# Each Laplacian row cut in two around the low halves of the mixing, and later transposes in the gate projection

## The edit

A Laplacian row becomes `laplacian_terms` (the horizontal sum, its edges, the product with the factor) and `laplacian_sums` (three scalar_tensor_tensor operations that end in `du`). In VectorE's order the two low halves that followed a row now stand between its two parts. On TensorE the four groups of transposes of `du` and the four of logits stand two to four tiles later in projection G.

```diff
                     def between_g(tt, m):
                         if (b - 2).exists():
-                            if (tt, m) in ((0, 3), (1, 1), (2, 0), (2, 2)):
-                                du_transpose(b - 2, ((0, 3), (1, 1), (2, 0), (2, 2)).index((tt, m)))
-                            if (tt, m) in ((1, 3), (2, 1), (3, 0), (3, 2)):
-                                logits(b - 2, ((1, 3), (2, 1), (3, 0), (3, 2)).index((tt, m)))
+                            if (tt, m) in ((1, 3), (2, 0), (2, 2), (3, 0)):
+                                du_transpose(b - 2, ((1, 3), (2, 0), (2, 2), (3, 0)).index((tt, m)))
+                            if (tt, m) in ((2, 1), (2, 3), (3, 1), (3, 3)):
+                                logits(b - 2, ((2, 1), (2, 3), (3, 1), (3, 3)).index((tt, m)))
...
             def laplacian(b, n):
+                laplacian_terms(b, n)
+                laplacian_sums(b, n)
+
+            def laplacian_terms(b, n):
...
                 dve.wait_ge(s_lq, b.at(4, n + 1))
                 dve.tensor_tensor(lqr, lqr, y, ALU.mult).then_inc(s_lap, 1)
+
+            def laplacian_sums(b, n):
...
                 dve.wait_ge(s_lap, b.at(20, 5 * n + 3))
                 dve.scalar_tensor_tensor(lqr, lhr, zs[:, 0, bass.ds(s, 1)], lqr, ALU.mult, ALU.add).then_inc(s_lap, 1)
...
-                    laplacian(b - 2, 0)
+                    laplacian_terms(b - 2, 0)
                 if now:
                     mixed_low(b, 6)
                     mixed_low(b, 7)
+                if lap:
+                    laplacian_sums(b - 2, 0)
...
-                    laplacian(b - 2, 3)
+                    laplacian_terms(b - 2, 3)
                 if now:
                     mixed_low(b, 14)
                     mixed_low(b, 15)
+                if lap:
+                    laplacian_sums(b - 2, 3)
```

More of the change, by code:

```diff
@@ L1229, in laplacian @@
             def laplacian(b, n):
+                laplacian_terms(b, n)
+                laplacian_sums(b, n)
+            def laplacian_terms(b, n):
                 r = LAP_ORDER[n]
                 y = x1h[:, r + 1, :]
-                s = b.index()
                 lhr, lqr = lh_of(b)[:, n % 2, :], lq_of(b)[:, n % 2, :]
@@ L1242, in laplacian @@
                 dve.tensor_tensor(lqr, lqr, y, ALU.mult).then_inc(s_lap, 1)
+            def laplacian_sums(b, n):
+                r = LAP_ORDER[n]
+                s = b.index()
+                lhr, lqr = lh_of(b)[:, n % 2, :], lq_of(b)[:, n % 2, :]
                 dve.wait_ge(s_lap, b.at(20, 5 * n + 3))
@@ L1446, in body @@
                     mixed_low(b, 7)
+                if lap:
+                    laplacian_sums(b - 2, 0)
+                if now:
                     if not before:
@@ L1459, in body @@
                 if lap:
-                    laplacian(b - 2, 1)
+                    laplacian_terms(b - 2, 1)
                 if now:
@@ L1463, in body @@
                     mixed_low(b, 11)
+                if lap:
+                    laplacian_sums(b - 2, 1)
                 if before:
@@ L1473, in body @@
                 if lap:
-                    laplacian(b - 2, 2)
+                    laplacian_terms(b - 2, 2)
                 if now:
@@ L1477, in body @@
                     mixed_low(b, 13)
+                if lap:
+                    laplacian_sums(b - 2, 2)
+                if now:
                     if not before:
```

## The program it belongs to

```python
h = einsum('bct,bcd->bdt', x, weights[subjects])
xk = h + xx * maa_k          # xx = shifted h - h; the same for v, r, g
r, k, v = xr @ Wr.T, xk @ Wk.T, xv @ Wv.T ; g = gelu(xg @ Wg.T)
# ... chunks of attention, group norm ...
x = x + (yn * g) @ Wo.T
du = zX * lap_x(x) + zY * lap_y(x) + zR * x * (1 - x)
logits = du @ Wr + br        # softmax, top 1, capacity B*T/E
x = x + experts(du)
```

## Baseline

| | before |
|---|---|
| median of 3 runs | 1057.68 us |
| profiled execution, its span | 1061.98 us, 1060.2 us |
| granted TensorE clock, mean | 0.971 |
| PE busy | 975.4 us (92%) |
| DVE busy | 738.3 us (70%) |
| ACT busy | 515.8 us (49%) |

### One profiled run, no edit

The page is one execution under the profiler, slowest core; times in us unless marked ns, Lnnn a source line. Parts: engine busy times, 40 slices in busy tenths (PEclk is TensorE's granted clock), DMA queues, the critical chain, the costliest instruction groups (busy, mean ns, idle before and its releaser), DMA issues.

```text
span 1060.2 us, 18819 instructions
## 1 busy us (share of the span) xinstructions
PE 975.4 (92%) x7488; PEld 760.5 (72%) x7488; DVE 738.3 (70%) x1469; ACT 515.8 (49%) x835; POOL 138.1 (13%) x106
## 2 busy tenths in 40 slices
PE   5789999999999999999999999999989499999994
PEld 2666787678677767776786777677867388888783
DVE  2775763786889588767958895887698656474642
ACT  3754763573476348335734763483353044444430
POOL 0003010000200020011002000200202303242422
PEclk9889999999999999989999999999998699999997
DMA  7008504002300410130024004101512364857643
GB/s 265 32 10 306 204 1 140 2 1 80 140 1 1 148 73 1 60 125 37 0 80 141 2 1 164 58 1 75 213 37 76 118 221 90 249 115 227 146 69 40
DMA packets 38981, 99.36 MB, mean 94 GB/s; under 512 B 5890, under 2 KB 6146, under 8 KB 34802
## 3 DMA queue, kind: packets, MB, share of 16 engines
q1 hardware_dynamic: 30034, 70.82, 19.4%
q0 software_dynamic: 8864, 27.40, 9.8%
HBM read 58.23 MB, written 35.78 MB: 89 GB/s over the span
## 4 chain that ended last, share of the span: by engine, by line
PE 57%; DVE 17%; DMA 9%; ACT 9%; issue 5%; SPq 1%; POOL 1%; ACTq 0%; DVEq 0%; POOLq 0%
PE bank L489 14%; PE bank L491 12%; PE bank L490 12%; PE bank L503 4%; DMA w_raw<-in_w 3%; DMA xw<-in_wcond 3%; PE bank L620 2%; PE bank L586 2%; PE bank L679 2%; DMA b_sb<-in_b 2%; PE bank L665 2%; ACT mix_hi L911 2%; DVE mixed_even L1213 2%; ACT mixed_even L901 2%; PE bank L687 1%
## 5 line engine op out<-in xcount | busy, mean ns | idle before, releaser
L489 PE MATMUL bank<-mix_hi,p_hi 128*128 128x512 f32 x384 | 156.6, 408 | 17.8 <-DVE mix_lo L1219 13.0
L491 PE MATMUL bank<-mix_hi,p_lo 128*128 128x512 f32 x384 | 150.9, 393 | 0.0
L490 PE MATMUL bank<-mix_lo,p_hi 128*128 128x512 f32 x384 | 150.9, 393 | 0.0
L1647 POOL TENSOR_TENSOR rdec<-kr,rpow 128x512 f32<-128x512 f32 x24 | 31.2, 1325 | 549.8 <-ACT zt L946 386.7
L489 PEld LDWEIGHTS bank<-mix_hi,p_hi 128*128 128x128 f32 x384 | 72.9, 190 | 36.4 <-DVE mix_lo L1219 18.1
L1369 DVE TENSOR_TENSOR att<-bank,decay 128x512 f32<-128x512 f32 x128 | 81.3, 683 | 5.0 <-PE bank L679 4.5
L491 PEld LDWEIGHTS bank<-mix_hi,p_lo 128*128 128x128 f32 x384 | 72.8, 190 | 15.8
L490 PEld LDWEIGHTS bank<-mix_lo,p_hi 128*128 128x128 f32 x384 | 73.0, 190 | 13.0
L1697 POOL DMA_INDIRECT out_rows<-res,tok_i x32 | 60.6, 1893 | 146.7 <-DVE res L1595 139.4
L901 ACT ACTIVATE mixed_even<-hs,maa_not 128x512 f32<-128x512 f32 x64 | 46.0, 719 | 54.6 <-DVE mix_lo L1219 54.5
L1213 DVE SCALAR_TENSOR_TENSOR mixed_even<-hs,maa_sb,mixed_even 128x512 f32<-128x512 f32 x64 | 48.0, 751 | 22.7 <-ACT mixed_even L901 22.7
(11 more groups left out here) (195 smaller groups left out, 2295.0 us busy)
## 6 DMA issues: line engine op xcount, KB each, us to landing
w_raw<-in_w SPq DMA_DIRECT2D x16, 1024.0 KB, 13.1
slots<-du POOLq DMA_DIRECT2D x8, 1032.0 KB
rows_sb<-slots SPq DMA_DIRECT2D x8, 1032.0 KB, 7.6
xw<-in_x SPq DMA_DIRECT2D x32, 256.0 KB, 3.1
xw<-in_wcond SPq DMA_DIRECT2D x32, 256.0 KB, 3.7
x1h<-in_x SPq DMA_DIRECT2D x8, 1024.0 KB, 4.9
out_rows<-x1h SPq DMA_DIRECT2D x8, 1024.0 KB, 6.1
x1h<-x1h SPq DMA_DIRECT2D x16, 224.0 KB, 4.1
```

The lines of the kernel that those rows point to most:

```text
L489: pe.matmul(dst, lhs_hi, rhs_hi, start=start, stop=False)
L490: pe.matmul(dst, lhs_hi, rhs_lo, start=False, stop=False)
L491: return pe.matmul(dst, lhs_lo, rhs_hi, start=False, stop=stop)
```

## Timing with the edit

The edit saved 1.4% of the run time.

The changed kernel takes 1042.61 us (median of 4 runs, 1040.87 to 1043.12); the kernel before takes 1057.27 us beside it. The ratio is 0.9859, 95% interval 0.9842 to 0.9876: 14.7 us faster, outside the range of 1044.5 to 1054 that was forecast.

What follows compares the result with a forecast made beforehand. TensorE, busy 92% of the span, was taken to bound the kernel where the change acts. 1057.7 us, minus 13 for two low-half waits, plus 5 for the later residual, late logits about zero, gave 1049 us, range 1044.5 to 1054.

Steps and rivals of the forecast that it cites:

- Both waits go: Middle batches: TensorE's two waits for low halves, 2.2 us, vanish in each of six batches with Laplacian rows: 13 us gained.
- About 5 us come back, since the transposes wait 0.7 to 1 us for the residual: Gate projection: later sums and x1h load move the residual from 545.54 to about 547.3; about 5 us lost over six batches.
- The transposes must stand later: Gate projection: transposes move from 2.7 us into it to some 5.5 us, still waiting 0.7 to 1 us for the residual.
- The last logits behind the end of the projection are about zero: Inside the 1.1 us DMA wait: next load starts some 0.8 us sooner, scores and router later; about zero together.
- its first term: Gain per batch from both low-half waits of TensorE going: 2.2 us, or 13 us over six batches.
- the 0.8 us for the residual: Gate projection: the loss from transposes waiting 0.7 to 1 us for the later residual, about 5 us over six batches.
- The strongest way to the slower side: x1h load meets xw loads, residual slips 3 us more, TensorE held over 2.2 us a batch: about 1062 us; slower 0.04.

## Afterwards

### Why the prediction fell short: the direction was right, the gain was 14.7 us and not 8.7

The main cause of the measured gain is that TensorE no longer stands still for two low halves in projections K and R, in each of six batches: the stretch from the start of K to the output product shrank from 24.57 to 21.77 us, and the transposes, which stand later by about the time gained, hardly wait in their place (0.13 us at most). With the rows left whole and only TensorE's order changed, the stretch stayed at 24.6 us and the kernel took 1060.5 us against 1056.4 before.

Point by point:

- **"Both waits go", right; 2.2 us a batch, too little.** The forecast was that the low halves come 2.25 us earlier when the last three operations of a row are moved behind them, more than either wait. Measured from the start of the batch, the one for K came at 15.04 us in place of 17.40, and the one for R at 26.91 in place of 30.15 (there the earlier end of K adds to the move). But the waits cost 2.8 us, not the 0.62 + 1.54 us of idle time that their rows show. In the kernel before:

```profile
525.25 0.39 PE L490 MATMUL bank<-mix_lo,p_hi 128*128 128x512 f32 x1
525.47 0.39 PE L491 MATMUL bank<-mix_hi,p_lo 128*128 128x512 f32 x1
527.41 0.50 PE L489 MATMUL bank<-mix_hi,p_hi 128*128 128x512 f32 x1 [1.54 <-DVE mix_lo L1219]
527.74 0.40 PE L490 MATMUL bank<-mix_lo,p_hi 128*128 128x512 f32 x1
```

  A matmul of 512 columns is drawn 0.39 us long, yet the next starts 0.23 us after it. The start at 527.41 is 1.94 us behind the last one: 1.71 us lost, and 0.1 us more until the next (0.33 us in place of 0.23). The other wait loses 0.9 us in the same way. Six times 2.8 us is 16.8 us, where the forecast had 13. The Trainium skill's page "Perfetto Trace Analysis", section "Tensor Engine Instruction (MATMUL, LD_WEIGHTS)", says that a matmul's reported end is estimated and not observed; the overlap of 0.16 us between neighbours here agrees.

- **"About 5 us come back, since the transposes wait 0.7 to 1 us for the residual", wrong.** They waited 0.13 us at most, and this was the step with the largest error. The forecast left ScalarE's last high half where it had stood, 42.9 us into the batch, and put the sums and the reload of `x1h` behind that. But that high half came 41.5 us into the batch (ended at 525.39 of a batch that began at 483.86), the last sum ended at 44.5 us instead of 45.8, and the residual started at 49.3 us instead of about 50.8. The transposes, 5.4 to 5.6 us into the gate projection, found it ready or all but ready.

  About 1.0 of the 1.4 us comes from TensorE. K ends 0.9 us sooner, so ScalarE is through the four evacuations of K 23.6 us into the batch in place of 24.5, and VectorE's mixing tiles behind them start at 24.3 in place of 25.2. With only the first two rows cut, so that VectorE's work behind K and R stood in the old order, the last high half ended at 42.0 us, the last sum at 43.1 in place of 44.05, and the residual started at 48.1 in place of 49.0. The other 0.4 us comes with the cuts of the two later rows. The earlier end of R is not needed for it: before, ScalarE came to the evacuations of R only 40.4 us into the batch, 4 us after TensorE had gone on to the output product.

- **"The transposes must stand later", right, and dearer than it looked.** With the rows cut and the transposes left 2.7 us into the gate projection, TensorE waited 2.7 us for the residual in each batch. K and R won 2.8 us, the gate projection lost 2.9 us, and the kernel took 1058.4 us: no gain. The cut is the gain, and the move is what keeps it.

- **"The last logits behind the end of the projection are about zero", wrong by some 0.5 us a batch.** The projection's end did start the next load sooner (1 us, against the same kernel with those logits before the last tile), and the DMA wait went (about 1 us a batch). But VectorE's router, 4 us of small operations ahead of the masks, starts only after the last logits. The scores of chunk 1 wait for those masks and grew from 1.1 to 2.5 us; the scores of chunk 0 wait for the router's first step, which frees the bank of the logits, and grew from 1.1 to 1.4 us. The net is a loss of some 0.5 us a batch. With the last logits put back before the last tile, the scores were 1.17 us each, the DMA waits came back with 3.4 us in five batches, and a batch took 92.7 to 92.8 us where the full change takes 93.1 to 93.4.

- **The sum.** Per batch: -2.8 for the low halves, -1.0 for the DMA wait, +0.3 and +1.3 for the scores, 0 for the residual: -2.2 us, and over six batches about 13 us. The forecast had -2.2 and +0.8. That its first term is the measured total is luck: the waits were priced 0.6 us too low and the late logits about as much too low, and the two cancel. What is left of the error per batch is the 0.8 us for the residual. The remaining 1.5 us or so of the 14.7 lie outside these batches, where start-up alone varies by 2 us from one traced execution to another; they are not assigned to a part of the change.

- **The strongest way to the slower side** was a residual 3 us later that holds up the transposes. It is not what the full change does. The kernel with the cut alone and the old places on TensorE comes near it by another route: the residual stayed within 0.5 us of its old time, and TensorE came 2.8 us sooner.

### What to carry to other kernels

When a wait of the leading engine goes, ask again where every engine that feeds on it stands. Those that were paced by it move up too, but not by as much: here the chain to the residual moved up by 1.0 us where TensorE gained 2.8. What TensorE needs from such a chain then comes late for it, and its place in TensorE's program has to be moved later by about the time gained. Take the cost of a TensorE wait from start to start of the matmuls around it, and not from the idle figure. Before small work is put behind the end of a stage to fill a wait, look at what it releases on the other engines.

### What the runs showed of the hardware

In a stream of 512-column matmuls of the split products (fp32r tiles), with a new weight load each, starts are 0.23 us apart at a granted clock of 1.00, while each is drawn 0.39 us long. The `xw` product, on plain f32 tiles, has four 512-column matmuls in 1.88 us, each drawn 0.59 us long: starts (1.88 - 0.59) / 3 = 0.43 us apart. The Trainium skill's page "TensorE: Matmul & The Clock Gate", section "Back-to-back issue gap", gives about 216 ns as the isolated gap of a single matmul of 512 columns at the full clock, which the split products nearly meet. It also gives 131 ns a matmul for a sustained stream; no stretch of this kernel shows that, and the measured 0.23 us decides here.

A DMA wait of 1.85 us in the middle of the kernel was followed by a granted clock of 0.50 between 468 and 472 us in the profiled execution of before, and that batch took 4 us longer than its neighbours, of which about 1 us is the longer wait itself. The kernel with the cut alone stood still 2.69 us for its residual at 542 us, and its granted clock stayed at 1.00 through that stretch and the next:

```profile
540.00:545.00 5.00, 2.84 (x17) 2.48 (x18) 2.48 (x4) 0.94 (x2) 0.00 (x0) 1.00 0.39 136
545.00:560.00 15.00, 14.93 (x113) 12.15 (x111) 7.13 (x20) 8.50 (x14) 2.52 (x2) 1.00 0.41 113
```

So the length of one wait alone does not tell whether the clock falls; what does is not settled by these runs.
